# Second layer: where VectorE takes the row extremes of the first feed-forward weights

**Profiler page.** The page is one execution under the profiler, slowest core; times in us unless marked ns, Lnnn a source line. Parts: engine busy times, 40 slices in busy tenths (PEclk is TensorE's granted clock), DMA queues, the critical chain, the costliest instruction groups (busy, mean ns, idle before and its releaser), DMA issues.

```text
span 928.8 us, 15067 instructions; the slowest of 8 cores (921.2 to 928.8 us)
## 1 busy us (share of the span) xinstructions
PE 700.5 (75%) x5526; PEld 379.7 (41%) x5526; DVE 648.0 (70%) x1561; ACT 526.0 (57%) x828; POOL 308.1 (33%) x359
## 2 busy tenths in 40 slices
PE   0267689999999977799864577466798666788877
PEld 0235423333333344466632245343332544354645
DVE  6858778888989658667858587765897552655452
ACT  4736358888778861457861366454476225245543
POOL 4866200000370306437735554553019231200000
PEclk9998589999999966658995567677798567677969
DMA  9100310000000043000020101300000600310000
GB/s 232 52 1 1 85 30 2 1 2 1 1 2 2 1 107 89 2 1 2 2 58 0 38 1 71 97 1 1 1 1 1 155 1 20 82 44 1 1 1 14
DMA packets 14724, 27.91 MB, mean 30 GB/s; under 512 B 1626, under 2 KB 10810, under 8 KB 14394
## 3 DMA queue, kind: packets, MB, share of 16 engines
q1 hardware_dynamic: 14650, 26.94, 11.0%
HBM read 26.62 MB, written 0.32 MB: 29 GB/s over the span
## 4 chain that ended last, share of the span: by engine, by line
PE 46%; DVE 25%; ACT 9%; POOL 6%; issue 5%; DVEq 4%; POOLq 3%; DMA 1%; ACTq 0%
PE ps L1288 8%; PE ps L1260 7%; DVE mx L1908 6%; PE ps L1236 6%; PE ps L1368 4%; PE ps L1149 3%; PE ps L1358 2%; PE ps L1157 2%; PE ps L1249 2%; DVE q L1798 2%; POOL xs L714 2%; DVE attn L2093 1%; POOL arena L782 1%; DVE arena L2010 1%; DVE attn L1826 1%
## 5 line engine op out<-in xcount | busy, mean ns | idle before, releaser
L1908 DVE TENSOR_REDUCE mx<-ps 128x1 f32<-128x1024 f32 x160 | 193.7, 1218 | 28.6 <-PE ps L1236 28.5
L945 ACT ACTIVATE work<-ps 128x512 f32<-128x512 f32 x320 | 185.8, 594 | 48.4 <-PE ps L1260 43.3
L1260 PE MATMUL ps<-arena 112*128 112x512 bf16 (+1 forms) x384 | 123.2, 356 | 3.2 <-ACT arena L963 2.2
L1288 PE MATMUL ps<-work,values 128*32 128x256 f32 (+2 forms) x1344 | 108.7, 395 | 0.8 <-ACT oT L971 0.5
L1236 PE MATMUL ps<-arena 112*128 112x512 bf16 x320 | 103.5, 412 | 7.1 <-DVE mx L1908 4.1
L1149 PE MATMUL ps<-weights,work 96*128 96x288 bf16 (+5 forms) x246 | 68.1, 446 | 15.7 <-DVE arena L2155 10.5
L1157 PE MATMUL ps<-ident,stk 128*112 128x128 bf16 x480 | 43.5, 265 | 35.3 <-DVE stk L1833 23.1
L1260 PEld LDWEIGHTS ps<-arena 112*128 112x128 bf16 x384 | 35.0, 99 | 80.6 <-issue 37.7
L1368 PE MATMUL ps<-identf,arena 128*77 128x128 f32 x320 | 55.7, 329 | 10.5 <-ACT arena L1058 8.3
L818 POOL TENSOR_TENSOR arena<-arena,mx 128x1232 f32<-128x1232 f32 x20 | 44.8, 2242 | 53.5 <-DVEq L2013 52.9
L1053 ACT ACTIVATE work<-ps 77x512 f32<-77x512 f32 x80 | 44.4, 588 | 31.0 <-PE ps L1368 31.0
(11 more groups left out here) (234 smaller groups left out, 1427.6 us busy)
## 6 DMA issues: line engine op xcount, KB each, us to landing
arena<-in_wrows_dram SPq DMA_DIRECT2D x5, 648.0 KB, 7.5
stk<-in_wrows_dram SPq DMA_DIRECT2D x5, 648.0 KB, 8.9
bias_row<-in_bias_dram SPq DMA_DIRECT2D x2, 1584.0 KB, 11.7
arena<-in_wctxT_dram SPq DMA_DIRECT2D x2, 1296.0 KB, 9.0
sw_row<-weight_scales_dram SPq DMA_DIRECT2D x2, 864.0 KB, 4.5
weights<-in_wfc_dram SPq DMA_DIRECT2D x4, 432.0 KB, 8.0
sw_row<-weight_scales_dram SPq DMA_DIRECT2D x2, 720.0 KB, 5.2
arena<-in_wkvT_dram SPq DMA_DIRECT2D x2, 648.0 KB, 5.6
```

The source lines that it names most:

```text
L945: act.activation(probs[0:kn, slot, half * 512:(half + 1) * 512], ps[0:kn, half, :], ACT.Exp).then_inc(at.exp_done, 1)
L1260: ins = pe.matmul(ps[0:kn, half, (q % 2) * SQ:(q % 2) * SQ + w], kk[0:SK, h, k0:k0 + kn], qstk[0:SK, h, q0:q0 + w], start=True, stop=True)
L1288: ins = pe.matmul(ps[32 * q:32 * q + VW, 6, o0:o0 + SQ], value_columns(vals, kn, kt, units[i].block(q)[0]), probs[0:kn, slot, q * SQ:(q + ...
L1908: dve.tensor_reduce(mx[:, j, i, 0:1], src, AX.X, ALU.max).then_inc(at.pass1_free, 1)
```

**Timings so far.**

| | us |
|---|---|
| median of three runs | 932.06 |
| lowest, highest | 931.5, 948.08 |
| the profiled execution's own time | 930.62 |
| its span (slowest core; the cores have 921.2 to 928.8) | 928.8 |
| VectorE busy (70%) | 648.0 |
| TensorE busy (75%) | 700.5 |
| second layer: projections | about 604 to 643 |
| second layer: self-attention | about 643 to 723 |

**Reference program.**

```python
def quant_linear(q, s, qsum, w, b):
    wmax = jnp.max(w, axis=1)
    wmin = jnp.min(w, axis=1)
    sw = (wmax - wmin) / 255.0 + 1e-08
    zw = _ste_round(-wmin / sw) - 128.0
    qw = jnp.clip(_ste_round(w / sw[:, None]) + zw[:, None], -128.0, 127.0)
    acc = jnp.einsum('bnk,ok->bno', q, qw) - qsum * zw
    return acc * (s * sw) + b
...
q8, s, sm = quant_act(layer_norm(x, ln1_g, ln1_b, 1e-06))
q = quant_linear(q8, s, sm, wq1, bq1); k = ...; v = ...     # projections
x = x + quant_linear(quant_act(attn(q, k, v)), wo1, bo1)    # self-attention
...                                                         # cross-attention
h = gelu(quant_linear(q8, s, sm, wfc1, bfc1))               # wfc1: 1152 x 288
return x + quant_linear(quant_act(h), wfc2, bfc2)           # wfc2: 288 x 1152
```

**Modification.** In the second layer VectorE takes all 24 row extremes in the ten steps of the projections' loop, at two places of each step, and the self-attention starts with piece 24. The distribution of the pieces over the four units of the second layer's attention is a new one: 14, 14, 9 and none, with none left over (before: 12, 18, 18, none, and 13 left over). The first layer is as it was.

```diff
@@ def piece_steps(units, i)
-    return (range(12), (*range(6), *range(6), 6, 6, 6, 6, 7, 7), (*range(4), *range(4), *10 * [LATER]), ())[i]
+    return ((0, 1, 1, 2, 3, 3, *range(4, 12)), (0, 0, 1, 1, 2, 3, 4, 4, 5, 5, 6, 6, 7, 7), (0, 1, 1, *6 * [LATER]), ())[i]
@@ block.vector
+            AHEAD = 2 * RF
@@ def attend
-                piece = 0
+                piece = AHEAD if layer else 0
@@ the loop over the projections
+                    ahead_of = (0, 4, 8, *range(10, AHEAD + 1, 2))
+                    middle = ahead_of[step] + (4 if step < 2 else 1)
                     if 0 <= step - 1 < NT:
                         leftover(st_qkv, step - 1, g0 + step - 1, step - 1 < nt, True)
+                    for n in range(ahead_of[step], middle) if l else ():
+                        feed_forward_piece(l, n)
                     if 0 <= step - 2 < nt:
                         copy_queries(st_qkv, step - 2, g0 + step - 2, queries_of(self_units[l]))
...
                     if 0 <= step - 1 < nt:
                         low_part(st_qkv, step - 1, g0 + step - 1, True, False)
+                    for n in range(middle, ahead_of[step + 1]) if l else ():
+                        feed_forward_piece(l, n)
```

**Forecast.** It took VectorE to limit the self-attention but not the projections, where a chain through VectorE's scaling and GpSimd's additions did; 0.8 - 2.4 - 2.5 = -4.1 us gave 928.0 us, range 924.5 to 931.3.

**After the run.** The edit saved 0.65% of the run time.

The changed kernel takes 925.49 us (median of four runs) against 931.83 us for the kernel before (also four); the ratio is 0.9935, with a 95% interval of 0.9919 to 0.9951. One run of each was in a slower state of the chip (951.99 and 948.08 us), and the ratio goes by the others. It is faster by 0.65%, or about 6 us. The profiled execution took 925.29 us, and the span of its slowest core is 923.5 us (before 928.8).

What follows compares the result with a forecast made beforehand.

Steps and rivals of the forecast that it cites:

- The extremes cost 0.8 us in the projections: Second layer's projections: 24 added row extremes (8.7 us) mostly fit VectorE's waits; steps 0 to 3 lose 0.8 us.
- The strongest way to the other side: Projections: extremes delay hand-offs to ScalarE and GpSimd every step, all 8.7 us on the chain; 4.9 us won, 935.9 us.
- The last maximum ends 2.4 us earlier: Self-attention: VectorE's pieces in the 24 steps with maxima fall from 14.2 to 11.8 us, so the last maximum ends 2.4 us earlier.
- the prices of the forecast: VectorE's pieces in the self-attention: 0.36 us net per row extreme, 0.46 per third, 1.8 for six scale steps.
- What follows only shifts: After the projections, maxima and tail: the rest was to move in time only, with no term in the sum.
- TensorE sits idle 3.2 us, 2.5 us come back: Attention's tail: TensorE idles 3.2 us ahead of L1412 during VectorE's clips; hiding them returns 2.5 us, leaving a 0.7 us wait.

**Why the prediction was right in its direction and low in its size.**

The forecast was 928.0 us, a gain of 4.1 us, in a range of 924.5 to 931.3 us; measured were 925.49 us and a gain of 6.3 us.

**The main cause.** The row extremes of the first feed-forward weights (8.7 us of VectorE's work) stood in the self-attention, where VectorE has no time to spare, and they held back what comes behind them on two engines. TensorE turns the feed-forward weights only behind VectorE's last division. In the kernel before, TensorE's own part ended at 719.55 us, but VectorE was at the last pieces of these weights' preparation (joins, scale steps and clips) until 722.15 and ended the division at 722.65; TensorE went on at 722.75. GpSimd was just as late. It starts its 29.3 us of feed-forward rows when the scale steps are done; these stood behind all 24 extremes, 7.4 us ahead of the last maximum, and its first row for VectorE's clips was there 0.15 us after VectorE could have used it. With the extremes taken in the projections, the scale steps end 34 us ahead of the last maximum, clips and GpSimd's rows are done by 710.7, 7.7 us before TensorE turns the weights, and its wait there is 2.4 us shorter. In the same way the last four maxima lost 2.0 us of work between them and another 1.0 us behind them: TensorE no longer idles 2.57 us ahead of the last unit, and its clock no longer falls.

Two runs bear on this. With the scale steps and clips alone moved back to where they had been, GpSimd was late again, the wait from TensorE's last transposes to the weights grew from 1.14 to 5.93 us, and the kernel took 931.55 us, no faster than the kernel before (931.22 us there): GpSimd's rows alone are enough to hold the end. With the extremes alone put back among the maxima and everything else kept ahead of the last one, the maxima took 49.0 us instead of 40.9 (41.7 in the kernel before) and the kernel took 933.68 us. No run clears the end of the attention while the maxima carry just the load that they had before, so what an order inside the attention can win at best is open.

**"The extremes cost 0.8 us in the projections": held.** They cost 0.61 us for 8.7 us of work. VectorE waited there 1.4 us in each 3.3 us step for GpSimd and TensorE, and a step with two extremes still takes 3.3 us. The strongest way to the other side, that all 8.7 us lie on the chain, didn't come about.

**"The last maximum ends 2.4 us earlier": too much by 0.55 us, and 1.01 us of it came behind that maximum.** The last maximum ended 0.84 us earlier. The sum put eight thirds (row extremes of the second weights, 0.46 us each) among the maxima of the kernel before, but two of them stood behind the last maximum, ahead of the row parts on which the last unit waits. Without them the row parts come 1.01 us sooner behind the maximum, which makes 1.85 us together. By the starts of the maxima (core 0 before, core 7 after), the first twelve went from 18.2 to 20.0 us, the next eight from 16.0 to 15.4, the last four from 7.4 to 5.4. The shortfall is in the first twelve: by the prices of the forecast, six scale steps and eight thirds in place of twelve extremes add 1.1 us there, and 1.8 us were measured. The scale steps (1.8 us in the forecast) took 2.2: the first five maxima of the changed kernel, which would come every 1.13 us without pieces, start at

```profile
660.33 1.23 DVE L1909 TENSOR_REDUCE mx<-ps 128x1 f32<-128x1024 f32 x1 [3.76 <-PE ps L1236]
...
661.74 1.21 DVE L1909 TENSOR_REDUCE mx<-ps 128x1 f32<-128x1024 f32 x1
...
663.44 1.16 DVE L1909 TENSOR_REDUCE mx<-ps 128x1 f32<-128x1024 f32 x1
...
665.08 1.23 DVE L1909 TENSOR_REDUCE mx<-ps 128x1 f32<-128x1024 f32 x1 [0.22 <-issue]
...
667.04 1.21 DVE L1909 TENSOR_REDUCE mx<-ps 128x1 f32<-128x1024 f32 x1
```

The row parts of the first unit took another 0.24 us more than before (0.57 instead of 0.33 us between two maxima). Why both are longer is open.

**"What follows only shifts": failed, and this is most of what was missed.** The last unit took 1.98 us less (17.34 to 15.36 us) with the same instructions. The windows of the kernel before (core 0; each line has the stretch, its length, the busy us of TensorE, its weight loads, VectorE, ScalarE and GpSimd, the granted clock, DMA) show a granted clock of 0.50, which is 1.2 GHz. It held for 6.8 us, from 701.54 to 708.37, where the changed kernel has 1.00 (2.4 GHz) throughout the last unit:

```profile
700.00:702.00 2.00, 0.00 (x0) 0.00 (x0) 1.76 (x6) 0.00 (x0) 2.00 (x5) 0.88 0.00 0
702.00:704.00 2.00, 1.57 (x12) 1.18 (x12) 2.00 (x5) 0.52 (x1) 2.00 (x5) 0.50 0.04 8
704.00:706.00 2.00, 2.00 (x14) 0.64 (x12) 2.00 (x6) 1.56 (x5) 1.82 (x3) 0.50 0.00 0
706.00:708.00 2.00, 2.00 (x14) 0.64 (x12) 0.87 (x2) 1.11 (x3) 1.87 (x3) 0.50 0.00 0
```

TensorE had idled from 699.86 to 702.43, waiting for the row parts. The Trainium skill (TensorE: Matmul & The Clock Gate, "What's actually happening") says that a gate sets the array's clock by how busy TensorE has lately been, to one of two levels. The runs agree: with extra VectorE work that made TensorE idle for 2.35 us in the same place the clock fell to 0.50 for 3.4 us and the last unit took 15.98 us; with extra matmuls in that gap it stayed at 1.00 and the unit took 15.23 us. That is 0.75 us for 3.4 us at the lower level. At the same rate, as an estimate, the 6.8 us of the kernel before cost 1.5 us, so that some 0.5 of the 1.98 us isn't traced to the clock. GpSimd's work beside the unit isn't the reason, as the unit took 15.39 us with it; VectorE's ten thirds beside it in the kernel before weren't tested. The first transposes of the weights, at 0.50 behind the 3.2 us wait before, run at 1.00 after it, which is 0.53 us of the gain. The clock's gain in the last unit counts in the result only because the work of VectorE and GpSimd behind it was moved out of its way too.

**"TensorE sits idle 3.2 us, 2.5 us come back": held.** The stretch from TensorE's last transposes to the weights fell by 2.37 us (3.51 to 1.14), and what is left is the wait of 0.73 us for the last division. The forecast named VectorE's clips, and they did stand there. It didn't say that the clips hang on GpSimd's rows: with the scale steps late, VectorE sat idle for 4.84 us in the middle of the clips until GpSimd's row was there.

**The balance.** Forecast 0.8 - 2.4 - 2.5 = -4.1; measured 0.61 - 0.84 - 1.01 - 1.98 - 2.37 - 0.53 = -6.1 us by the start of the weights' copies. So 2.5 us of the gain (the last unit and the weights' first transposes at the higher clock) were in no term of the forecast, and 0.5 us that it counted on didn't come. In the profiles the rest of the program was another 0.88 us shorter and the part ahead of the projections 1.92 us longer. The code of both is the same, and neither is explained.

**What to carry to other kernels.**

Before work is moved off the limiting engine, ask what other engine waits for the end of that work: here 8.7 us of extremes held back 29 us of rows on GpSimd, and with these rows late again the lighter attention gave nothing (931.55 us). Fill an engine's waits in another stage before reordering inside a full one: 8.7 us of work cost 0.6 us in the one and 8.2 us in the other. And look for short idle stretches of TensorE ahead of a dense part: what they cost is their own length and then a slower clock behind them.

**What the runs showed of the hardware that was not expected.**

- Two idle stretches of TensorE of nearly the same length, in the same place, cost different amounts: with 2.57 us the clock was at 0.50 for 6.8 us (the last unit 1.98 us longer than in the changed kernel), with 2.35 us for 3.4 us (0.75 us longer than with matmuls in the gap).
- VectorE's clips of 96x1152 (L1719 and L1721) took 1.79 and 1.62 us while GpSimd worked on rows of the same width, and 0.80 and 0.76 us directly afterwards. The Trainium skill (SBUF — State Buffer, "Summary: rules for kernel authors") says that when VectorE in a two-port mode and GpSimd meet, the one that issues second is blocked until the first has finished; the rows fit that, but no run here isolates it.
